# Router-scaled expert inputs built in transposed form from weights spread through DRAM, with a plain rotation of three banks

### What is the reference?

```python
def ffn(x, w_router, w_gating, w_gate, w_up, w_down):      # 8 experts, F = 512
    cw = softmax(x @ w_router) * softmax((x @ w_gating) / 0.1)
    cw = cw / (sum(cw) + 1e-9)                             # one weight per token and expert
    g = einsum('bsh,ehf->ebsf', x, w_gate)
    u = einsum('bsh,ehf->ebsf', x, w_up)
    y = einsum('ebsf,efh->ebsh', silu(g) * u, w_down)
    return einsum('ebsh,bse->bsh', y, cw)

x = layernorm(x + local_and_dilated_attention(x))          # chunks of 16; dilation 3
x = layernorm(x + cross_attention(x, ctx_768))
x = layernorm(x + ffn(x))
```

### What was edited?

Each router weight now has the form cwT on 32-partition blocks, is written to DRAM by four transfers for each group, and is read back one expert at a time, 512 weights spread over all 128 partitions (cwb). GpSimd multiplies the already transposed tokens by it. ScalarE makes one more copy of the transposed tokens for each group (x2K), because their first buffer is reused. The transposes on TensorE are gone, and the three banks rotate plainly. Beside that, the gather of the values is cut differently (v_loc has the tokens that the dilated rest needs, the two kinds of write have a semaphore each), and the table AT has new places for many steps. The diff, cut:

```diff
-GATE_BANK, UP_BANK, XS_BANK = (0, 2, 2, 1), (1, 0, 0, 2), 1
+BANKS = [k % 3 for k in range(2 * 32 - 1)] + [1]

-LOC_DMAS = WIN * QUAD
-ATR_DMAS = 2 * WIN * QUAD
+PARTS = ((NLOC + DIL, 0, 0), (NLOC + DIL, 1, 1), (NBLK - 1, 2, 1))
+LOC_DMAS = (WIN + len(PARTS)) * QUAD
+ATR_DMAS = WIN * QUAD

 AT = {      # every engine has new places; of the new steps:
+    "POOL": ("xs", 1): (0, 1), ("xs", 2): (4, 2), ("xs", 3): (8, 2), ("xs", 4): (10, 1), ... ("xs0",): (30, 2)
+    "SP": ("xs", 1): (0, 0), ("xs", 2): (1, 1), ("vs",): (2, 0), ... ("xs", 3): (5, 2), ... ("cs",): (25, 0),
+        ("st",): (30, 2), ("cb",): (31, 1)

 # SyncE
+                    elif name == "cs":
+                        ...
+                        sp.wait_ge(cw_ready, g + 1)
+                        for i in range(P // BLK):
+                            sp.dma_start(cwd[:, i, :], cwT[BLK * i:BLK * (i + 1), :]).then_inc(cw_out, 16)
+                    elif name == "cb":
+                        sp.wait_ge(cw_out, 16 * (P // BLK) * (g + 1))
+                        ...
+                        load_share(0)
+            def load_share(e):
+                sp.dma_start(cwb[:, :], shares[e:e + 1, :].broadcast_to([P, TOK])).then_inc(cwb_in, 16)
+                    if place == "xs":
+                        sp.wait_ge(xs_ready, E * f + n)
+                        load_share(n)

 # TensorE
-            def scaled_tokens(f, e):
-                pe.wait_ge(xs_ready, E * f + e + 1)
-                for b in range(T):
-                    ins = nc_pe.transpose(xs_ps[:, b * P:(b + 1) * P], xs[:, b, :], ident)
-                ins.then_inc(xsT_done, 1)
-                        if c == 3:
-                            pe.wait_ge(xsH_ready, ...)
-                            pe.wait_ge(xsL_ready, ...)
-                        elif c == 2:
-                            pe.wait_ge(silu_ready, NCH * f + n)
-                        elif n >= 1 or before is not None:
-                            pe.wait_ge(h_ready, NCH * f + n - 1)
+                        bank_free(f, 2 * n, before)
...
-                        if c == 2:
-                            pe.wait_ge(h_ready, NCH * f + n)
-                        else:
-                            pe.wait_ge(silu_ready, NCH * f + n)
+                        bank_free(f, 2 * n + 1, before)
+            def bank_free(f, k, before):
+                m = last_user(k)
+                if m >= 0 or before is not None:
+                    pe.wait_ge(h_ready if m % 2 else silu_ready, NCH * f + m // 2 + 1)

 # ScalarE
-                sc.copy(xsH[:, e % 2, :], xs_ps[:, :]).then_inc(xsH_ready, 1)
+                sc.copy(xsH[:, e % 2, :], xs[:, :]).then_inc(xsH_ready, 1)
+            def keep_tokens(g):
+                act.wait_ge(xs_ready, E * g)
+                sc.copy(x2K[:, :], x2T).then_inc(x2K_ready, 1)

 # VectorE
-                ve.tensor_tensor(xsL[:, e % 2, :], xs_ps[:, :], xsH[:, e % 2, :].bitcast(F32), ALU.subtract)\
+                ve.tensor_tensor(xsL[:, e % 2, :], xs[:, :], xsH[:, e % 2, :].bitcast(F32), ALU.subtract)\
+                        ve.transpose(cwT[:, :], cw[:, :, :].rearrange("p e b -> p (e b)")).then_inc(cw_ready, 1)

 # GpSimd
-                pool.wait_ge(xsT_done, E * f + e)
-                po.tensor_tensor(xs[:, :, :], x2[:, :, :], cw[:, :, e:e + 1].broadcast_to([P, T, P]), ALU.mult)\
+                pool.wait_ge(cwb_in, 16 * (E * f + e + 1))
+                pool.wait_ge(xsL_ready, E * f + e)
+                po.tensor_tensor(xs[:, :], tokens, cwb[:, :], ALU.mult).then_inc(xs_ready, 1)
```

More of the change, by code:

```diff
@@ L127, in steps_of, with last_user @@
     return steps
-GATE_BANK, UP_BANK, XS_BANK = (0, 2, 2, 1), (1, 0, 0, 2), 1
-DVE_ATT_LINKS = 22
+BANKS = [k % 3 for k in range(2 * 32 - 1)] + [1]
+def last_user(k):
+    m = k - 1
+    while BANKS[m] != BANKS[k]:
+        m -= 1
+    return m
+DVE_ATT_LINKS = 23
 DVE_FFN_LINKS = 3
@@ L163, in build_decoder @@
         y_ps = ps("y_ps", [P, BANK])
-        xs_ps = ring[XS_BANK]
+        bias_ps = ring[1]
         h_at = -(-nc.sbuf_base // 32) * 32
@@ L187, in build_decoder @@
         hH = sb("hH", [P, 4, 512], F32R)
-        xs = sb("xs", [P, T, P])
+        xs = sb("xs", [P, TOK])
         xsH, xsL = sb("xsH", [P, 2, 512], F32R), sb("xsL", [P, 2, 512], F32R)
@@ L239, in build_decoder @@
         lmax, lsum, lrec = (sb(n, [P, 2 * T]) for n in ("lmax", "lsum", "lrec"))
-        cw = sb("cw", [P, T, E])
+        cw = sb("cw", [P, E, T])
+        cwT = sb("cwT", [P, E * T])
+        cwb = sb("cwb", [P, TOK])
+        x2K = sb("x2K", [P, TOK])
         csum, crec = sb("csum", [P, T]), sb("crec", [P, T])
-        v_loc = nc.dram_tensor("v_loc", [NLOC, T, BLK, P], F32, kind="Internal").ap()
-        v_atr = nc.dram_tensor("v_atr", [DIL, T, PADT // DIL, P], F32, kind="Internal").ap()
-        params_in, rows_out = sem("params_in"), sem("rows_out")
+        v_loc = nc.dram_tensor("v_loc", [NLOC, T, PADT // DIL, P], F32, kind="Internal").ap()
+        v_atr = nc.dram_tensor("v_atr", [DIL, T, BLK, P], F32, kind="Internal").ap()
+        cwd = nc.dram_tensor("cwd", [E * T, P // BLK, BLK], F32, kind="Internal").ap()
+        shares = cwd.rearrange("(e b) i t -> e (b i t)", e=E)
+        params_in, loc_out, atr_out = sem("params_in"), sem("loc_out"), sem("atr_out")
         piece_in = [sem(f"piece_in{n}") for n in range(4)]
@@ L284, in walk @@
                         run_ffn(n, place)
-                    if run_att:
-                        for name, *args in steps[n][place]:
-                            run_att(name, args)
+                    for name, *args in steps[n][place]:
+                        if name != "xs":
+                            if run_att:
+                                run_att(name, args)
+                        elif run_ffn:
+                            run_ffn(args[0], "xs")
                 if not run_ffn and n < PIECES:
                     run_att("piece", (n,))
-        def no_ffn(n, place):
-            pass
         def keys(view, j, s):
@@ L337, in step @@
                         for j in range(NLOC):
[L338 to L339 removed]
+                            sp.dma_start(v_loc[j, :, 0:BLK].rearrange("b k c -> k b c"), vS[BLK * j:BLK * (j + 1)])\
+                                .then_inc(loc_out, 16)
                         for r in range(DIL):
[L341 to L342 removed]
+                            sp.dma_start(v_atr[r].rearrange("b k c -> k b c"), vS[r:r + DIL * (BLK - 1) + 1:DIL])\
+                                .then_inc(atr_out, 16)
@@ L343, in step @@
                     elif name == "vd":
-                        which, = args
-                        if which == "L":
-                            sp.wait_ge(rows_out, 16 * ROW_DMAS * (g + 1) + 16 * DIL)
+                        which, s = args
+                        if which == "L" and s == 0:
                             if not first:
                                 sp.wait_ge(pair_done[PAIR["av"]], done_at("av", g - 1))
[L349 to L357, removed]
+                            sp.wait_ge(loc_out, 16 * NLOC * (g + 1) + 16)
+                        elif which == "A" and s == 0:
+                            sp.wait_ge(atr_out, 16 * DIL * (g + 1))
@@ new lines, in step @@
+                        for y in range(QUAD):
+                            at = CHUNK * (QUAD * s + y)
+                            own, cut = slice(at, at + CHUNK), slice(BLK * y, BLK * (y + 1))
+                            if which == "L":
+                                sp.dma_start(Vst[own, 0:NLOC, :, y, :].rearrange("p j b c -> p (j b) c"),
+                                             v_loc[:, :, CHUNK * s:CHUNK * (s + 1), cut]
+                                             .rearrange("j b k c -> k (j b) c")).then_inc(vloc_in, 16)
+                                for j, r, half in PARTS:
+                                    if half == s:
+                                        sp.dma_start(Vst[own, j, :, y, :],
+                                                     v_loc[NLOC - 1, :, r:r + DIL * (CHUNK - 1) + 1:DIL, cut]
+                                                     .rearrange("b k c -> k b c")).then_inc(vloc_in, 16)
+                            else:
@@ L360, in step @@
                                              .rearrange("r b k c -> k (r b) c")).then_inc(vatr_in, 16)
-                                if s == 0:
-                                    sp.dma_start(Vst[own, NLOC + DIL, :, y, :],
-                                                 v_atr[0, :, BLK:, cut].rearrange("b k c -> k b c")).then_inc(vatr_in, 16)
-                                else:
-                                    sp.dma_start(Vst[own, NLOC + DIL:, :, y, :].rearrange("p j b c -> p (j b) c"),
-                                                 v_atr[1:DIL, :, BLK:, cut].rearrange("r b k c -> k (r b) c"))\
-                                        .then_inc(vatr_in, 16)
+                    elif name == "cs":
```

(97 more changed lines are left out.)

33 lines of the change are left out of this document (10 added, 23 removed), and 38 rows, old and new, of the table AT.

### What did one profiled run look like?

One profiled execution on the slowest core, in us unless ns is written; L12 is line 12 of the kernel. 1 busy time (PEld: TensorE's weight loads), 2 busy tenths in 40 slices (PEclk: granted clock), 3 DMA queues, 4 the chain that ended last, 5 costly groups with the idle time before them and its releaser, 6 DMA issues.

```text
span 1744.1 us, 46463 instructions
## 1 busy us (share of the span) xinstructions
PE 1569.0 (90%) x17414; PEld 1253.7 (72%) x17414; DVE 983.6 (56%) x1929; ACT 989.4 (57%) x1700; POOL 1107.8 (64%) x876
## 2 busy tenths in 40 slices
PE   3479999999999999999999999999999999999997
PEld 3357777777777777777777777877777777777776
DVE  3344565746547564565656556565555746556553
ACT  2244756656565655656656565665556656565654
POOL 4456666767667575666766666575656756666665
PEclk8579999999999999999999999999999999999999
DMA  3310010100101010010101001010010101001000
GB/s 92 104 31 12 3 41 1 41 2 22 21 1 41 1 32 11 8 35 1 41 2 25 18 1 42 1 35 9 9 34 1 41 2 26 17 2 32 1 7 7
DMA packets 124317, 37.11 MB, mean 21 GB/s; under 512 B 84210, under 2 KB 122100, under 8 KB 124148
## 3 DMA queue, kind: packets, MB, share of 16 engines
q1 hardware_dynamic: 122912, 34.01, 8.5%
q10 hardware_dynamic: 1236, 0.44, 0.1%
HBM read 21.80 MB, written 12.62 MB: 20 GB/s over the span
## 4 chain that ended last, share of the span: by engine, by line
PE 49%; issue 15%; SPq 13%; POOL 9%; DMA 8%; ACT 4%; DVE 1%; ACTq 1%; POOLq 0%; DVEq 0%
PE ring L572 8%; PE ring L574 7%; PE ring L573 7%; DMA v_atr<-vS 6%; PE pair L499 6%; POOL hL L1107 5%; PE y_ps L572 4%; PE y_ps L573 3%; PE y_ps L574 3%; SPq L358 3%; SPq L354 3%; SPq L342 3%; PE ring L567 2%; SPq L362 2%; DMA Vst<-v_atr 1%
## 5 line engine op out<-in xcount | busy, mean ns | idle before, releaser
L1107 POOL TENSOR_TENSOR hL<-sh,hH 128x512 fp32r<-128x512 f32 x512 | 660.2, 1295 | 438.7 <-ACT hH L753 434.1
L1011 DVE TENSOR_TENSOR sh<-sh,ring 128x512 f32<-128x512 f32 x512 | 347.0, 680 | 353.4 <-PE ring L574 280.6
L788 ACT ACTIVATE sh<-ring 128x512 f32<-128x512 f32 x512 | 307.7, 601 | 404.0 <-PE ring L574 348.0
L753 ACT CAST hH<-sh 128x512 fp32r<-128x512 f32 x512 | 315.8, 617 | 20.5 <-DVE sh L1011 20.5
L572 PE MATMUL ring<-xsH,wH 128*128 128x512 f32 x512 | 221.5, 433 | 34.2 <-issue 20.2
L572 PE MATMUL y_ps<-hH,wH 128*128 128x512 f32 x512 | 216.0, 422 | 22.2 <-issue 11.9
L572 PE MATMUL ring<-x2H,wH 128*128 128x512 f32 x512 | 216.8, 424 | 0.0
L573 PE MATMUL y_ps<-hL,wH 128*128 128x512 f32 x512 | 202.7, 396 | 0.0
L574 PE MATMUL ring<-xsH,wL 128*128 128x512 f32 x512 | 201.4, 393 | 1.3 <-issue 1.3
L573 PE MATMUL ring<-x2L,wH 128*128 128x512 f32 x512 | 202.4, 395 | 0.0
L574 PE MATMUL y_ps<-hH,wL 128*128 128x512 f32 x512 | 201.9, 394 | 0.0
(11 more groups left out here) (132 smaller groups left out, 2486.2 us busy)
## 6 DMA issues: line engine op xcount, KB each, us to landing
x_in<-in_x SPq DMA_DIRECT2D x16, 256.0 KB, 3.7
v_loc<-vS SPq DMA_DIRECT2D x64, 64.0 KB
Vst<-v_loc SPq DMA_DIRECT2D x128, 32.0 KB, 2.1
out<-yo SPq DMA_DIRECT2D x16, 256.0 KB, 2.3
Vst<-v_atr SPq DMA_DIRECT2D x128, 24.0 KB, 1.9
v_atr<-vS SPq DMA_DIRECT2D x32, 86.0 KB
sh<-in_w_gate SPq DMA_DIRECT2D x8, 256.0 KB, 4.4
sh<-in_w_up SPq DMA_DIRECT2D x8, 256.0 KB, 3.1
```

The lines of the kernel that those rows point to most:

```text
L753: sc.copy(hH[:, n % 4, :], sh[:, n % 4, :]).then_inc(hH_ready, 1)
L788: sc.activation(sh[:, n % 4, :], ring[GATE_BANK[n % FC]][:, :], ACT.Silu).then_inc(silu_ready, 1)
L1011: ve.tensor_tensor(sh[:, n % 4, :], sh[:, n % 4, :], ring[UP_BANK[n % FC]][:, :], ALU.mult)\
L1107: po.tensor_tensor(hL[:, n % 4, :], sh[:, n % 4, :], hH[:, n % 4, :].bitcast(F32), ALU.subtract)\
```

### How fast was the old version?

| what | before |
|---|---|
| median of 3 executions | 1742.58 us (1741.39 to 1742.66) |
| the profiled execution, its own time / its span | 1745.95 us / 1744.1 us |
| TensorE matmul busy | 1569.0 us (90%) |
| TensorE matmul busy, from 170 to 1735 us | 1466.38 of 1565 us |
| GpSimd / VectorE / ScalarE busy | 1107.8 / 983.6 / 989.4 us |
| granted TensorE clock, 270 to 370 us | 1.00 |
| chain that ended last | PE 49%, issue 15%, SPq 13%, POOL 9%, DMA 8%, ACT 4% |

### What did the forecast say?

The prediction took TensorE, at the full granted clock, to bound the kernel: 1742.6 - 56 (transposes) - 22 (waits) + 6 (weights in the open) = 1670.6 us, forecast as 1670 us, between 1632 and 1712 us.

### Did it help?

Run time went up by 3.4%.

| what | changed kernel |
|---|---|
| median of 4 executions | 1801.37 us (1792.35 to 1807.51); before, on the same chip, 1742.62 us |
| ratio to before, 95% interval | 1.0343 [1.0306, 1.0379]: slower |
| the profiled execution, its own time / its span | 1800.53 us / 1798.7 us |
| mean granted TensorE clock over the span | 0.922 (before 0.971) |

What follows compares the result with a forecast made beforehand.

Steps and rivals of the forecast that it cites:

- TensorE bounds the kernel, and what leaves its queue shortens the time almost one for one: Where the change acts, TensorE was said to be busy nearly all of each group at the full granted clock.
- 56 us for the transposes: On TensorE, removing 128 sets of four transposes of the scaled tokens, 0.44 us each, was to save 56 us.
- 22 us of waits gained: Of TensorE's 23.4 us idle before the transposes and 14.0 us before the up matmuls, 22 us counted as gained.
- 72 were counted: The whole predicted gain: 56 us of transposes and 22 us of waits, less 6 us added, from 1742.6 to 1670.6 us.
- Weights through DRAM hidden, 6 us in the open once: Two hops of 2.1 and 2.3 us, hidden in the loop, exposed before the first group's up projection: about 6 us.
- The rival of the prediction: Expert 3's weights queue behind some 28 issues: 7 us per group, 112 us lost, near 1780 us; slower had chance 0.07.
- GpSimd's scaling at 1295 ns: GpSimd's scaling may go from 1052 towards 1295 ns, 31 us over the run, mostly off the path.
- The range, 1632 to 1712 us: The bounds given for the whole kernel's time around the predicted 1670 us.
- the chance of 0.07 for slower: Chance given to the kernel being slower by over 0.2%; faster by over 0.2% had 0.9, within 0.2% 0.03.

### Why was the prediction wrong?

The main cause of the measured 59 us is that TensorE stood still for short times in each group, in or beside stretches of small matmuls, and that its clock fell from 2.4 to 1.2 GHz at these pauses. The mean granted clock went from 0.971 to 0.922. TensorE's idle time grew by 48 us (175.1 to 223.5 us), and its busy time by 6 us (1569.0 to 1575.2 us) although work worth 56 us by the prediction's count had left it: by that estimate some 62 us went to matmuls at the lower clock, more than the removed transposes were worth.

Runs took three sources of it away. With one VectorE operation moved ahead (the remainder of the scaled tokens of expert 1, that is what their rounding leaves over, which had stood behind the reductions of the attention scores) the kernel took 1771.0 us instead of 1801.4. With the attention-times-values steps at the wider places of before it took 1772.0 us; with both, 1739.4 us. With both, and 112 instructions that do nothing ahead of the loop so that its code lies otherwise in the 16 KB pieces that instructions come in, it took 1708.3 us, 1.8% less than the kernel before. These are 93 us (91 by the ratios) from three changes that move the loop's work but leave it as it is. For the first and the third, the change that took the pause away took the falls of the clock at its place away too. The second is not clean: with the wider places the falls behind the first attention-times-values step went in 8 of 14 groups though the pause in that step stayed, and the wider places also changed where the borders of the pieces fall in the later steps.

Point by point:

- **TensorE bounds the kernel, and what leaves its queue shortens the time almost one for one.** The first half held in the main: 90.6 of 100 us busy after, of 93.1 before, but not all at the full clock. The second half is the step that failed. It took the rate of TensorE as given, at the full granted clock. The clock depended on how the remaining work and the pauses followed each other, and the change reordered both: new places in the table for most steps, and a TensorE program 234 instructions shorter. The cost of that was put at nothing; it was the 48 us of idle time and some 62 us of lower clock above.
- **56 us for the transposes.** Nothing in the runs contradicts it, but none isolates it. In the kernel with all three sources removed, TensorE is busy 38 us less than before (1531.3 against 1569.0 us), at a slightly lower clock. With transposes of the identity put back into the kernel with the first two moves, it is busy 53 us more (1600.8 against 1548.0 us), but the time grew by only some 36 us (1777.5 against 1739.4 us, each by its ratio to before), since the added instructions also took the pause in the first attention-times-values step away and made another one at the start of the group.
- **22 us of waits gained.** None were. The transposes' waits (23.4 us) did go, but as much came back elsewhere: with all three sources removed TensorE is idle 175.8 us, before 175.1 us. In that kernel it waits 29.7 us for GpSimd's remainder of the hidden values (before 9.0 us), 26.8 us for the normalised tokens (before 6.0 us) and still 13.6 us for VectorE's product (before 14.0 us). The gain of that kernel is 32 us where 72 were counted: the 22 us of waits, and a clock of 0.963 against 0.971, (0.037 x 1707.1) - (0.029 x 1744.1) = 13 us, account for most of the rest; no run took these away.
- **Weights through DRAM hidden, 6 us in the open once.** In the steady groups they were hidden: GpSimd's scaling of the experts after the first waits 16.3 us in all, 13.2 of it for VectorE. In the open it cost more than counted: in the first group 6.6 us pass from the finished weights to GpSimd's scaling (97.4 to 104.0 us), the spreading transfer takes 3.3 us and not the 2.3 us taken for it, and the tokens' own rounding stands behind the scaling in ScalarE's order. TensorE waits 13.0 us there for the tokens' remainder, where it had waited 3.9 us for the scaled tokens: 9 us instead of 6. The rival of the prediction, that the third expert's weights come late behind the gather and cost 7 us in each group, did not come about.
- **GpSimd's scaling at 1295 ns.** It takes 1290. What was not seen was VectorE: its remainder of the scaled tokens went from 688 to 1331 ns in the mean, with both of its inputs now in SBUF. In the stretch looked at this is not what TensorE waited for: the late one took 0.68 us, and came late by its place in the order.
- **The range, 1632 to 1712 us.** It would have held the kernel with all three sources removed. It left no room for a fall of the clock, and the chance of 0.07 for slower was far too small for a change that moved nearly every step of a tuned order.

Two rivals fell. That the removed transposes had kept the clock up: the kernel before, with all its transposes, lost clock too (0.960 against 0.971) when nothing but the place of its code was changed, and took 1759.8 us; and the kernel without them, with the three sources removed, reached 0.963. That the new table alone was to blame: the new data path with the old table took 1776.9 us. A third, that the new data path costs time as such, holds only in part: with the three sources removed it is 32 us faster than before, though GpSimd, VectorE and the first group are slower with it. The closer places of the attention-times-values steps also slowed the kernel before, to 1756.0 us. The three sources are not independent. In the changed kernel the shift of the code alone gave 28 us; it took away the pause of 2.06 us in the first attention-times-values step, but the one in the last of these steps grew from 0.95 to 1.92 us. Behind the two moves it gave 31 us. What stays open is how much the distance of these steps counts beside the place of the borders in them, and how much of each source is the pause and how much the clock.

### What carries over to other kernels?

When TensorE bounds a kernel at the full clock, the work removed from it is only worth its time if the clock stays up: after a change look at the granted clock in short stretches before anything else, and then at what TensorE did ahead of each fall. In an engine that works in order, a short operation that TensorE will soon need must not stand behind one that itself waits for TensorE. And where a loop has dense runs of small matmuls, shift its code by about half a 16 KB piece and time it again, before a change that altered the number of instructions is judged: here this alone was worth 20 to 31 us. Look then at all pauses of TensorE that no wait in the profile explains, since a shift can take one away and lengthen another.

### What did the runs show of the hardware?

- **Instructions come in 16 KB pieces, and TensorE can run out of them.** 288 instructions of small matmuls, run through in 1.6 us, met two borders, and TensorE stood still for 1.7 to 2.4 us in each group of the changed kernel's loop; with one border in this step, it did not. The Trainium skill, page "Runtime: NRT & Kernel Launch", section "Instruction fetch mechanics", has blocks of 16 KiB or 256 instructions, the next one fetched while the current one runs, and the cost of a border mostly hidden. The size of the packets here agrees, and at more than half of the eight or nine borders in each group TensorE does not stand still; but the cost was not hidden at a second border soon after another in small matmuls (1.67 us in one group of the changed kernel, 2.19 us in one of the kernel before with its code shifted), nor just behind such a stretch (14 pauses of 1.44 us in the mean in the kernel before).
- **The clock fell with no long pause.** Behind a pause of 2.57 us, soon after 3.25 us of 64-column matmuls, it stood at 0.51 for 3.5 us. Behind a pause of 1.67 us within a dense step of small matmuls it stood at 0.51 for 6.7 us, and a further pause of 0.48 us lay inside that stretch. In the kernel before, pauses of 1.0 and 1.5 us stood further apart and the clock stayed at 1.00 in most groups.
- **VectorE slowed down with both inputs in SBUF, but only beside GpSimd.** The same subtraction took 688 ns in the mean with one input in PSUM, whether GpSimd worked or not. With both in SBUF it took 679 to 692 ns in the 16 cases in which no GpSimd instruction overlapped it in the trace, and 681 to 2050 ns, 1424 in the mean, in the other 112. The Trainium skill, page "SBUF — State Buffer", section "Who interferes with whom", says that a VectorE instruction with two SBUF inputs contends with a GpSimd instruction that reads SBUF, and that the ports the two share are an exclusive lock. The trace agrees.
